# An eight-core decoder kernel: attention normalised behind v, three scan states in the linear layer, a float32 output product

**Trace summary.** How to read it: one execution, slowest core, us unless ns; L and a number is a source line. 1 busy time by engine, 2 the same in 40 slices (tenths; PEclk the granted TensorE clock), 3 DMA queues, 4 the chain that set the end, 5 groups by cost and what they waited for, 6 DMA issues and landing times.

```text
span 514.1 us, 7135 instructions; the slowest of 8 cores (504.6 to 514.1 us)
## 1 busy us (share of the span) xinstructions
PE 443.9 (86%) x2088; PEld 296.7 (58%) x2088; DVE 389.7 (76%) x560; ACT 249.7 (49%) x426; POOL 222.6 (43%) x154
## 2 busy tenths in 40 slices
PE   3889988997889989598999699996499785999995
PEld 2558876665666643343434344442388563899994
DVE  1568557998689799898999978999898846553643
ACT  2554445776356365429677299322125351435330
POOL 0045345785357102604877337997437672000001
PEclk9989998999889999789999799999599987899998
DMA  8800026554236216000000700000026011335401
GB/s 202 298 1 1 1 51 138 124 124 124 62 78 199 68 31 155 1 1 0 0 2 1 262 3 2 0 1 0 2 82 246 0 69 55 124 124 217 152 1 41
DMA packets 11670, 39.13 MB, mean 76 GB/s; under 512 B 2016, under 2 KB 2400, under 8 KB 10352
## 3 DMA queue, kind: packets, MB, share of 16 engines
q1 hardware_dynamic: 11632, 38.67, 25.2%
HBM read 38.14 MB, written 0.52 MB: 75 GB/s over the span
## 4 chain that ended last, share of the span: by engine, by line
PE 44%; DVE 24%; issue 15%; ACT 8%; POOL 4%; DMA 3%; DVEq 1%; SPq 1%; POOLq 0%; ACTq 0%
PE psum L109 10%; PE psum L111 9%; PE psum L110 9%; PE psum L960 4%; DVE s_decay L1128 3%; DVE s_state L1146 3%; ACT r_p L559 3%; PE psum L439 2%; DVE s_state L1135 2%; DVE moments L129 2%; DMA f_scales<-in_f_scales 2%; PE psum L365 2%; DVE x L149 1%; ACT s_decay L1106 1%; PE psum L407 1%
## 5 line engine op out<-in xcount | busy, mean ns | idle before, releaser
L960 PE MATMUL psum<-f_xT,f_w 128*128 128x512 f32 x176 | 82.4, 625 | 1.9 <-ACT f_xT L1093 1.9
L138 POOL TENSOR_TENSOR var_eps<-mean_var,ln_eps 128x1 f32<-128x1 f32 x20 | 11.1, 554 | 129.5 <-DVE mean_var L131 129.3
L751 POOL TENSOR_TENSOR r_p<-r_p,r_inv_sum 128x768 f32<-128x768 f32 (+3 forms) x32 | 50.1, 1578 | 30.1 <-DVE r_inv_sum L685 29.6
L960 PEld LDWEIGHTS psum<-f_xT,f_w 128*128 128x128 f32 x176 | 34.4, 200 | 44.2 <-issue 43.5
L1298 POOL TENSOR_TENSOR s_decay<-s_decay,s_u 128x1024 f32<-128x1024 f32 x16 | 38.3, 2395 | 48.8 <-ACT s_decay L1106 34.3
L1306 POOL TENSOR_TENSOR s_y<-s_y,s_state 128x1024 f32<-128x1024 f32 x16 | 45.0, 2810 | 12.4 <-DVE s_state L1156 12.4
L1106 ACT ACTIVATE s_decay<-s_dt,s_a 128x512 f32<-128x512 f32 x64 | 40.9, 711 | 17.6 <-DVE s_state L1146 17.5
L559 ACT ACTIVATE r_p<-psum,r_neg_max 128x384 f32<-128x384 f32 (+3 forms) x64 | 33.3, 527 | 30.9 <-DVE r_neg_max L666 18.9
L1146 DVE TENSOR_TENSOR_SCAN s_state<-s_decay,s_state 128x1028 f32<-128x1028 f32 x16 | 44.1, 2758 | 1.0
L972 PE MATMUL psum<-f_down,f_hT 128*128 128x512 f32 x88 | 39.1, 598 | 0.0
L109 PE MATMUL psum<-w_xl,w_hi 128*128 128x256 f32 x128 | 36.6, 286 | 0.0
(11 more groups left out here) (201 smaller groups left out, 1125.1 us busy)
## 6 DMA issues: line engine op xcount, KB each, us to landing
w_raw<-in_w_chunks SPq DMA_DIRECT2D x8, 1536.0 KB, 6.6
f_words<-in_f_words SPq DMA_DIRECT2D x17, 512.0 KB, 4.8
f_scales<-in_f_scales SPq DMA_DIRECT2D x17, 256.0 KB, 4.8
r_raw<-in_wqkv SPq DMA_DIRECT2D x3, 1024.0 KB, 12.3
l_raw<-in_l_w SPq DMA_DIRECT2D x4, 768.0 KB, 9.4
x<-in_x SPq DMA_DIRECT2D x4, 256.0 KB, 5.6
r_raw_o<-in_wout SPq DMA_DIRECT2D x1, 1024.0 KB, 13.4
l_wo_raw<-in_l_wo SPq DMA_DIRECT2D x1, 1024.0 KB, 4.8
```

What stands on the lines that cost most here:

```text
L751: nc.gpsimd.tensor_tensor(p, p, k.r_inv_sum[:, u % 2, :, None].broadcast_to([P, 2, cols]), ALU.mult).then_inc(k.r_p_ok, 1)
L960: done = nc.tensor.matmul(plan.psum((what, t)), k.f_w[:, col:col + P], k.f_xT[:, c, :], start=c == 0, stop=c == NE - 1)
```

**Old kernel.**

- median of 3 runs: 514.92 us (514.69 to 515.09)
- the profiled execution: 515.6 us
- its span: 514.1 us (cores 504.6 to 514.1)
- TensorE busy: 443.9 us, 86%
- VectorE: 389.7 us, 76%
- ScalarE: 249.7 us, 49%
- GpSimd: 222.6 us, 43%
- read from HBM: 38.14 MB

**Computes.**

```
L0 attention: q, k, v = x Wqkv^T, 16 heads of 32, rope on q and k,
              softmax(q k^T / sqrt(32), causal) v, then Wout
L0 mixing:    q', k' = ctx Wq^T + bq, ctx Wk^T + bk ; out = x softmax(q' k'^T)^T   (over channels)
L0 FFN:       weights in FP4 with a scale per 128 inputs; down(silu(gate x) * up x) / rms
L1 linear:    q, k, v = x W^T + b, phi = elu + 1,
              context = phi(q) * cumsum over tokens(phi(k) * v) / sqrt(32), then Wo and bo
L1 scan:      u = silu(causal conv of 4 taps(ctx W_in^T)); B, C, dt from u; dt = softplus(dt)
              state_n[t] = exp(dt A_n) state_n[t-1] + dt u B_n[t]    (16 states n, 512 channels)
              y = sum over n of state_n C_n + D u;  out = y * silu(x)
L1 FFN:       down(silu(gate x) * up x), hidden width 2048
```

**Patch.** What it does, by stage:

- Front: the loads of the mixing weights, of ctx and of rope's table are issued behind all three weights of q, k and v (they stood behind the first and second). ScalarE runs one exponential at the start. The weights of k and v are split in four chunks each, the first bank's products follow the chunks. Mixing products, energies and turns go behind other banks. TILES starts with tile 1 and not 2. Wout is loaded when the last bank is full, behind the first three pieces of FP4 weights, and split in the steps 6, 8, 10 and 12 by ScalarE and one step later by VectorE.
- Attention: GpSimd's multiplication of p by 1/sum goes. Instead, once per tile, TensorE spreads the 16 heads' 1/sum over a bank (16 products of 32 output rows with the identity), ScalarE copies it to SBUF, VectorE multiplies the finished sum over v by it, ScalarE makes its high and GpSimd its low part. New distances: TURN 2 (was 3), SPREAD 3, WEIGH 4 (was 5), SCALE 5. The causal masks are issued behind both scores.
- Mixing and softplus: one piece of unpacking less here (it and part of the next move to the states 0 to 4); the positive parts and the first step of the polynomial go to ScalarE; the last norm is written ahead of the rest of the softplus; the projection's bank is 3 and the last mixing product's 0.
- States: GpSimd waits for scan n before it weighs state n+2 and adds state n-1. The B and C rows and the hidden products stand behind gate products by a table. Three states are late (were two), one residual instead of two is added inside the loop.
- Linear: the rows of state 15 are made behind the first two banks; the output product is 16 float32 calls, the split of context and Wo goes; the last context is made in two halves; the biases are added by GpSimd ahead of the late states' additions. The first wide weight's low part leaves this stage.
- Gate: its thirds are made by VectorE (one) and GpSimd (two); the own products stand ahead of the last turned slice.

The diff, cut to its core ("..." marks what is left out):

```diff
-TILES = [2, 1, 3, 0]
+TILES = [1, 2, 3, 0]
...
-TURN, WEIGH, PROJECT, WRITE = 3, 5, 7, 9
+TURN, SPREAD, WEIGH, SCALE, PROJECT, WRITE = 2, 3, 4, 5, 7, 9
...
+OUT_WEIGHT = {6 + 2 * c: c for c in range(NE)}
...
-        if part == 0:
-            sp.dma_start(k.m_w[:], d["m_w"]).then_inc(k.m_w_in, 16)
-            sp.dma_start(k.m_bias[:], d["m_bias"]).then_inc(k.m_w_in, 16)
-            sp.dma_start(k.m_ctx[:], d["m_ctx"]).then_inc(k.m_ctx_in, 16)
-        if part == 1:
-            sp.dma_start(k.rope[:], d["rope"]).then_inc(k.rope_in, 16)
+    sp.dma_start(k.rope[:], d["rope"]).then_inc(k.rope_in, 16)
+    sp.dma_start(k.m_w[:], d["m_w"]).then_inc(k.m_w_in, 16)
+    sp.dma_start(k.m_bias[:], d["m_bias"]).then_inc(k.m_w_in, 16)
+    sp.dma_start(k.m_ctx[:], d["m_ctx"]).then_inc(k.m_ctx_in, 16)
...
+def out_weight_load(k, sp):
+    k.r_plan.wait_full(sp, ("qkv", NT - 1, 2))
+    sp.dma_start(k.r_raw_o[:], k.d["wout"]).then_inc(k.r_w_in[3], 16)
...
+    def first_product():
+        tag = ("qkv", 0, 0)
+        plan.wait_free(pe, tag)
+        for c in range(NE):
+            pe.wait_ge(k.r_xh_ok, c + 1)
+            pe.wait_ge(k.r_wq_hi_ok, c + 1)
+            nc.tensor.matmul(plan.psum(tag), k.r_xh[:, c, 0:P], k.r_w_hi[:, c, 0:E], start=c == 0, stop=False)
...
-        pe.wait_ge(k.r_p_ok, u + 1)
         for j in range(2):
             tag, out = ("PT", u, j if is_long(u) else 0), head_place(k, plan, "PT", u, j)
+            plan.wait_released(pe, ("S", u, j))
             if j in heads_apart(u):
...
+    def spread_inverses(qt, place):
+        pe.wait_ge(k.r_inv_sum_ok, place + 1)
+        plan.wait_free(pe, ("inv", qt))
+        for head in range(H):
+            f, row = head // HPT, head % HPT * HD
+            done = nc.tensor.matmul(plan.psum(("inv", qt))[row:row + HD, f * P:(f + 1) * P],
+                                    k.r_inv_sum[:, place % 2, head:head + 1].broadcast_to([P, HD]), k.ident[:],
+                                    start=True, stop=True)
+        plan.filled(done, ("inv", qt))
     def project(qt, place):
-        plan.wait_released(pe, ("PV", last_unit(qt)))
-        pe.wait_ge(k.r_wo_lo_ok, 1)
+        pe.wait_ge(k.r_al_ok, place + 1)
+        pe.wait_ge(k.r_wo_lo_ok, NE)
         plan.wait_free(pe, ("y", qt))
...
+    act.wait_ge(k.s_cut_ok, 1)
+    nc.scalar.activation(k.act_warm[:], k.s_cut[:, 0:1], ACT.Exp)
...
+        if ended(step - SPREAD):
+            qt, place = ended(step - SPREAD)
+            plan.wait_full(act, ("inv", qt))
+            norm_wait_slot(k, act, 0, place)
+            plan.released(nc.scalar.copy(k.summed[:, place % 2, :], plan.psum(("inv", qt))), ("inv", qt))
         if 0 <= step - TURN < UNITS:
             copy_turned(step - TURN)
-        if ended(step - WEIGH):
-            plan.wait_full(act, ("PV", step - WEIGH))
-            nc.scalar.copy(k.r_ah[:, ended(step - WEIGH)[1] % 2, :], plan.psum(("PV", step - WEIGH))).then_inc(k.r_ah_ok, 1)
+        if ended(step - SCALE):
+            qt, place = ended(step - SCALE)
+            plan.wait_released(act, ("PV", step - SCALE))
+            nc.scalar.copy(k.r_ah[:, place % 2, :], k.r_att[:, place % 2, :]).then_inc(k.r_ah_ok, 1)
...
+    def scale_attended(u):
+        qt, place = ended(u)
+        plan.wait_released(dve, ("inv", qt))
+        plan.wait_full(dve, ("PV", u))
+        plan.released(nc.vector.tensor_tensor(k.r_att[:, place % 2, :], plan.psum(("PV", u)),
+                                              k.summed[:, place % 2, :], ALU.mult), ("PV", u), PAIRS)
...
-        if 1 <= step <= UNITS:
-            u = step - 1
-            cols = (UNIT[u][0] + 1) * P
-            pool.wait_ge(k.r_inv_sum_ok, u + 1)
-            p = k.r_p[:, u % 4, :, 0:cols]
-            nc.gpsimd.tensor_tensor(p, p, k.r_inv_sum[:, u % 2, :, None].broadcast_to([P, 2, cols]),
-                                    ALU.mult).then_inc(k.r_p_ok, 1)
+        if ended(step - SCALE):
+            place = ended(step - SCALE)[1]
+            pool.wait_ge(k.r_ah_ok, place + 1)
+            nc.gpsimd.tensor_tensor(k.r_al[:, place % 2, :], k.r_att[:, place % 2, :],
+                                    k.r_ah[:, place % 2, :].bitcast(F32), ALU.subtract).then_inc(k.r_al_ok, 1)
...
+BROADCAST_BEHIND = {("g", 0): 0, ("u", 0): 1} | {("g", t): t - 1 for t in range(3, FT)} | {
+    ("y", 0, 0): 10, ("y", 0, 4): 11, ("y", 1, 0): 12, ("y", 1, 7): 13, ("y", 2, 8): 14}
...
-UNPACK_MIXING = range(UNPACK_IN_STEPS, UNPACK_IN_STEPS + 4)
+UNPACK_MIXING = range(UNPACK_IN_STEPS, UNPACK_IN_STEPS + 3)
 UNPACK_SOFTPLUS = UNPACK_MIXING[-1] + 1
-UNPACK_BESIDE = {4: UNPACK_SOFTPLUS + 1}
+UNPACK_BEHIND = {2 * (i - UNPACK_SOFTPLUS) - 1: i for i in range(UNPACK_SOFTPLUS + 1, PIECES)}
-LATE = 2
+LATE = 3
...
-RESIDUALS = {DS - 5: 0, DS - 4: 1}
...
+    order += [(("ym", lt), (0, 1, 2, 3)[lt]) for lt in range(NT - 1)] + [("proj", 3)]
+    order += [(("ym", NT - 1), 0)] + [(("dt", t), 4 + t) for t in range(NE)]
...
+    act.wait_ge(k.s_min_ok, 1)
+    nc.scalar.activation(k.s_poly[:], k.s_abs[:], ACT.Identity, scale=-1 / 4, bias=k.s_cut[:, 4:5]).then_inc(k.s_poly_ok, 1)
+    for f in range(NE):
+        plan.wait_full(act, ("xT2", f))
+        plan.released(nc.scalar.copy(k.f_xT[:, f, :], plan.psum(("xT2", f))), ("xT2", f))
...
-    for f in range(NE):
-        plan.wait_full(act, ("xT2", f))
-        plan.released(nc.scalar.copy(k.f_xT[:, f, :], plan.psum(("xT2", f))), ("xT2", f))
-    for t in range(EARLY - 1):
-        silu_gate(t)
+    for t in range(NE):
+        plan.released(nc.scalar.activation(k.s_dt[:, t, :], plan.psum(("dt", t)), ACT.Relu,
+                                           bias=k.s_small[:, t, TAPS + 1:TAPS + 2]), ("dt", t))
+    silu_gate(0)
...
+    mixed(0)
     unpack(k, dve, UNPACK_MIXING[1])
-    mixed(0)
-    unpack(k, dve, UNPACK_MIXING[2])
     norm_write(k, dve, 1, 0, 0)
     mixed(1)
-    unpack(k, dve, UNPACK_MIXING[3])
+    unpack(k, dve, UNPACK_MIXING[2])
     norm_write(k, dve, 1, 1, 1)
     rows_low()
-    positive_parts()
...
     mixed(2)
+    unpack(k, dve, UNPACK_SOFTPLUS, 0)
+    unpack(k, dve, UNPACK_SOFTPLUS, 1)
+    norm_write(k, dve, 1, 2, 2)
...
-    unpack(k, dve, UNPACK_SOFTPLUS, 0)
-    norm_write(k, dve, 1, 2, 2)
-    unpack(k, dve, UNPACK_SOFTPLUS, 1)
     mixed(3)
-    dve.wait_ge(k.s_min_ok, 1)
-    nc.vector.tensor_scalar(k.s_poly[:], k.s_abs[:], -1 / 4, 1 / 3, ALU.mult, ALU.add).then_inc(k.s_poly_ok, 1)
     norm_write(k, dve, 1, 3, 3)
-    unpack(k, dve, UNPACK_SOFTPLUS, 2)
...
+        if n in UNPACK_BEHIND:
+            unpack(k, dve, UNPACK_BEHIND[n], 0)
+            unpack(k, dve, UNPACK_BEHIND[n], 1)
+        if n - 1 in UNPACK_BEHIND or n == 0:
+            unpack(k, dve, UNPACK_BEHIND.get(n - 1, UNPACK_SOFTPLUS), 2)
...
+    norm_write(k, dve, 2, 0, 0)
+    add_residual(1)
+    linear_weights_low(k, dve, DS - LATE)
+    norm_write(k, dve, 2, 1, 1)
     add_residual(2)
-    state_entry(k, dve, DS - LATE)
+    state_entry(k, dve, DS - LATE + 1)
     norm_write(k, dve, 2, 2, 2)
     add_residual(3)
-    state_drive(k, dve, DS - LATE)
+    state_drive(k, dve, DS - LATE + 1)
     norm_write(k, dve, 2, 3, 3)
     linear_input_low(k, dve)
...
+        pool.wait_ge(k.s_state_ok, n + 1)
         if n in RESIDUALS:
             inverse_rms(RESIDUALS[n])
-        if n - 1 in RESIDUALS:
-            norm_rstd(k, pool, 2, RESIDUALS[n - 1])
         if n == DS - LATE - 1:
-            inverse_rms(2)
-        if n + 2 <= DS - LATE:
-            state_weigh(k, pool, n + 2)
-        state_add(k, pool, n)
+            inverse_rms(1)
+            norm_rstd(k, pool, 2, 0)
+        state_weigh(k, pool, n + 2)
+        if n > 0:
+            state_add(k, pool, n - 1)
+    norm_rstd(k, pool, 2, 1)
+    inverse_rms(2)
+    state_weigh(k, pool, DS - 1)
     norm_rstd(k, pool, 2, 2)
     inverse_rms(3)
...
+            if e == 0 and part == 1:
+                state_rows(k, pe, DS - 1)
+    pe.wait_ge(k.l_wo_in, 16)
+    def output(tt, c):
+        rows = slice(tt * P, (tt + 1) * P)
+        return nc.tensor.matmul(plan.psum(("y", tt)), k.l_ctx[:, c, rows], k.l_wo[:, c, :], start=c == 0,
+                                stop=c == NE - 1)
+    for tt in range(NT // 2):
+        plan.wait_free(pe, ("y", tt))
+        for c in range(NE - 1):
+            if tt == 0:
+                pe.wait_ge(k.l_ctx_ok, c + 1)
+            output(tt, c)
+    pe.wait_ge(k.l_ctx_ok, NE)
+    for tt in range(NT // 2):
+        plan.filled(output(tt, NE - 1), ("y", tt))
+    pe.wait_ge(k.l_ctx_ok, NE + 1)
+    for tt in range(NT // 2, NT):
         plan.wait_free(pe, ("y", tt))
         for c in range(NE):
-            if tt == 0:
-                pe.wait_ge(k.l_cl_ok, c + 1)
-            rows = slice(tt * P, (tt + 1) * P)
-            done = split_matmul(nc, plan.psum(("y", tt)), k.l_ch[:, c, rows], k.l_cl[:, c, rows], k.l_wo_hi[:, c, :],
-                                k.l_wo_lo[:, c, :], c == 0, c == NE - 1)
+            done = output(tt, c)
```

(44 more changed lines are left out.)

505 lines of the change are left out of this document (266 added, 239 removed).

**Outcome.** Change in run time: -5.1%.

The changed kernel takes 488.11 us (median of 10 runs, 487.42 to 499.27), the kernel before 514.72 us: a ratio of 0.9491 (95% interval 0.9466 to 0.9515), 26.6 us. The forecast of 475.5 us lies 12.6 us lower; the range of 460 to 492 holds the time, the narrower band of 468 to 483 that went with the forecast doesn't. For the changed kernel this median is 484.2 us (9 in 10 cores are under 486.6), for the kernel before about 510.6.

A forecast was written before the change was run, and what follows sets the result against it. TensorE and VectorE were both taken as nearly full, with VectorE's SBUF instructions lengthened by GpSimd. Gains 6 + 2 + 6 + 1.5 + 19 + 3.5 + 1.5 = 39.5 us, off 515.6 with 0.7 less, gave 475.4, stated 475.5; range 460 to 492.

The forecast's parts named there:

- Front, -6: Up to the first scores: a table load and waits for k and v weights go; 6 us gained, ends 3 and 7.
- Attention's first half, -2: Seven pairs at 3.8 us instead of 4.4 gain 4, output-weight casts and subtractions return 2; ends 0 and 5.
- Second half, -6: Attention from tile 3's scores to the last scores: 48.2 us becomes about 40; 6 us gained taken, ends 2 and 10.
- Tail, -1.5: End of attention: added scaling and subtraction cost 1.3 us, removed multiply and step give about 3; ends +1.5 and -3.
- Mixing and states, -19: Mixing layer and state stage: earlier start and TensorE's stops removed; full sum -22.5 us, other end -10, 19 gained taken.
- Linear, -3.5: Linear layer: split and wide subtraction leave the chain, float32 output product adds 3.3 us; ends 0 and -5.5.
- the rule against the change: Linear layer: GpSimd's bias additions beside late scans cost 1.8 us a meeting, stop TensorE some 3 us; term falls to about zero.
- Gate, -1.5: Gate: one gated tile and one own product behind the last norm instead of four; 1.5 us gained, ends 0 and -2.5.
- Wide, 0: Wide layer: TensorE throughout and left alone by the change, so no gain or loss.
- the second: State stage: VectorE stays behind if GpSimd's work slips under the scan; term -10, 484.5 to 490 us; chance 0.15.
- the first: Attention: the round trip of score, maximum and exponential sets the pace, both halves keep it; 483 to 488 us; chance 0.22.
- The fifth: Change doesn't do what it says: split parts still precede the output product, or third late state blocks linear layer; chance 0.03.

The follow-up runs named there:

- experiment 2: Changed kernel plus GpSimd multiplies on an unused buffer during attention's first 28 units, with no attention step waiting for them: median core 492.9 us for 484.2.
- experiment 3: Changed kernel with TensorE waiting only for a tile's four last bank fills: median core 480.6 us for 484.2; same edit in the kernel before: 510.9 for 510.6.
- experiment 4: Changed kernel with the last two tiles' high-part casts one step earlier on ScalarE: median core 481.7 us for 484.2; instead with attention's output product in float32: 483.0.
- experiment 1: Changed kernel without GpSimd's wait for scan n ahead of its weighing and adding in the state stage: median core 509.4 us for 484.2.
- experiment 5: Changed kernel with GpSimd's four linear-layer bias additions moved behind the late states' additions and the second context: median core 482.1 us for 484.2.

**Why the prediction held where it did, and where it failed.**

- **Front, -6: held** (-6.6). The last bank of q, k and v was full 6.8 us sooner. How much each of its parts gave, no run separates.
- **Attention's first half, -2: failed, +2.7.** The pace of the step "seven pairs at 3.8 gain 4 us" was right: pairs are 3.82 us apart, and experiment 2 shows the cause as given. The gain of the seven was 2.7 us, output weight included, where 4 less 2 was forecast: before, they took 29.4 us from step 1 to tile 3 and not seven times 4.4. What failed is that the list of what the change adds had no term for the waits. The lines that repeat 24 and 32 of them are part of the change (experiment 3), and I took a wait already met for free. It was 2.4 us at tile 2 and 2.5 at tile 3. A row of the kernel before said so too: its first scores stood behind 2.16 us of "issue" with 24 waits, which I passed over. "VectorE waits for it at step 1 whether the scores start early or not" fell as well: in the changed kernel VectorE takes it up at 75.70 without a wait, and the chain of waits runs through TensorE's 32 turns for tile 3 into step 1.
- **Second half, -6: held** (-5.0).
- **Tail, -1.5: failed, +3.0.** The sum of the links was made as if ScalarE were free. The links were put at +1.3, and 1.1 is what stays when the order on ScalarE is mended (experiment 4), so that term was right as far as the two can be split; the order cost 1.9 more and had no term. What failed besides is the credit of 3 us for the removed multiply and the shorter distance: nothing of it came, and in the kernel before TensorE waited only 0.22 us for GpSimd's multiply in the tail:

```profile
167.05 0.41 PE L419 MATMUL psum<-ident,r_p 128*128 128x128 f32 x2 [0.22 <-POOL r_p L751]
```

  Both of the ends given (+1.5, -3) miss the 3.0.
- **Mixing and states, -19: right in mechanism, low by 2.8.** Scans are 2.32 us in the mean, gate pairs 7.13, stops 0. It came within 0.7 of the full sum of 22.5. That it hangs on GpSimd's order is experiment 1. "Linear layer under 7.5 us behind the products" was missed: 342.85 against 334.50, 8.35.
- **Linear, -3.5: low by 1.9.** The float32 product took 13.89 us (14.3 forecast), and nothing waited for GpSimd ahead of it. The stop of 3.04 us is the one that the rule against the change gave, "stop TensorE for some 3 us", with scans of 2.53, 3.19 and 3.75 us beside GpSimd's additions; experiment 5 takes 2.4 of it away. It should have been in the sum and not only an end of the range. The Trainium skill ("SBUF — State Buffer", Who interferes with whom) has a two-input VectorE instruction and a GpSimd one that reads SBUF exclude each other. The traces agree, in experiment 1 most plainly, where the two take turns. The Trainium skill (the same section) also says that `tensor_scalar` can contend with GpSimd when it runs in a 2-port mode, and that `tensor_reduce` never does on trn2. Experiments 1 and 2 agree: the one-tensor pass of 0.70 us became 2.48, and the maximum stayed at 0.544, though it reads PSUM here and so says little of the operation.
- **Gate, -1.5: held** (-1.1). **Wide, 0: failed, +2.7.** The step "the change leaves it alone" overlooked what the layer inherits, the clock: 2.0 of the 2.7 us.

Of the rivals, the second has the measured 488.1 us in its band (484.5 to 490), the first just misses it (483 to 488), and neither happened: the pairs did get faster, and VectorE did not fall behind in the states. A time inside a rival's band is not yet its mechanism. The fifth (480 to 486) happened in small: the third late state, with the bias additions beside it, stopped the linear layer for 3.04 us. The range held by its width: the mechanism of the largest term was right, and four misses of 2 to 5 us, two of them with the wrong sign, happened to fit in it.

**What to carry to other kernels.**

Count every wait that a change adds to an in-order queue, met or not, and wait for the last fill of a bank, not for each. Where two engines get in each other's way, the order of the idle one is worth more than its work: without one wait on GpSimd 25 of the 26.6 us are gone. Read the granted clock at the start of the stretch behind a stop, also where the code of that stretch is untouched.

**What the runs showed of the hardware that I had not expected.**

- A wait that is already met costs TensorE's queue about 0.1 us (24 of them made a stop of 2.37 us, 32 one of 2.50, which 4 don't).
- A VectorE instruction that meets a GpSimd one over SBUF loses about the same whatever its length: 0.74 us became 2.67, 0.70 became 2.48, the multiply's 1.22 became 3.20 and the scan's 2.30 became 4.27, each 1.8 to 2.0 us more, for GpSimd instructions of 2.17 us. So short passes suffer most in proportion.
- Two cores of one execution had TensorE's clock low at different places, core 7 at the start of the wide layer (0.50), core 3 in the gate ahead of it (0.71). Core 3 lost 0.7 us more in the gate and 2.0 less in the wide layer; the other 2.9 us between their spans had come up before the linear layer.
